# The order of x and y products at the start of a forward Fourier stage

### What does this kernel compute?

```python
v = h @ p_w + p_b                                   # 64 images, 64 x 64, 32 channels
v = transpose(v, (0, 3, 1, 2))
for i in range(4):
    x_ft = rfft2(v)                                 # only 12 x 12 low modes of two corners are used
    out_ft[:, :, :12, :12]  = einsum('bixy,ioxy->boxy', x_ft[:, :, :12, :12],  W1)
    out_ft[:, :, -12:, :12] = einsum('bixy,ioxy->boxy', x_ft[:, :, -12:, :12], W2)
    x1 = irfft2(out_ft)
    x2 = einsum('bcxy,cd->bdxy', v, w_w[i]) + w_b[i]
    v  = batch_norm(x1 + x2)                        # statistics over all images
    if i < 3: v = relu(v)
# then read out to one channel, an attention block and a mixture of experts of 64 wide rows
```

### What was edited?

The first y product stands behind x1 instead of x2. The list becomes x0 x1 | y0 x2 y1 x3 | x4 y2 x5 y3 | x6 y4 x7 y5 | y6 y7. Banks rotate with the position in the list, so the segment after the first one now starts with a y product, and y0 waits until all the transposes of x1 are done. ScalarE keeps three quarters of relu ahead of each y product's copies and one behind, now of chunk 2 around y0 and of chunk 3 around y1, and then does the four quarters of chunk 4 in one piece. SyncE's waits before loads name the new segment.

```diff
 FWD_FIRST = x_jobs(0) + x_jobs(1)
 FWD_PAIR = x_jobs(2) + y_jobs(0) + x_jobs(3) + y_jobs(1)
-FWD_SECOND = list(FWD_PAIR)
+FWD_SECOND = y_jobs(0) + x_jobs(2) + y_jobs(1) + x_jobs(3)
+FWD_THIRD = list(FWD_PAIR)
+FWD = (FWD_SECOND, FWD_THIRD, FWD_PAIR)
 FWD_LAST = y_jobs(0) + y_jobs(1)
...
-AFTER_X = (FWD_SECOND,)
+AFTER_X = (FWD_SECOND, FWD_THIRD)
 AFTER_XY = (FWD_PAIR, FWD_LAST)
...
-                            pe_done(fwd_pair(m, c // 2 - 2), FWD_PAIR, place(FWD_PAIR, "xd", 2 + c % 2, q, 1))
+                            pe_done(fwd_pair(m, c // 2 - 2), FWD[c // 2 - 2], place(FWD[c // 2 - 2], "xd", 2 + c % 2, q, 1))
                         load_forward(c, q)
...
-                if kind == "mix" and j == 0:
+                if kind == "mix" and j == 0 or seg is FWD_SECOND and j == 0:
                     return -1
...
                 for i in range(PAIRS - 1):
-                    run(FWD_PAIR if i else FWD_SECOND, fwd_pair(m, i), m, i)
+                    run(FWD[i], fwd_pair(m, i), m, i)
...
                 act.wait_ge(sc_ready, m + 1)
-                for c in range(3):
+                for c in range(2):
                     for q in range(4):
                         relu_forward(m, 0, c, q)
-                    if c == 1:
-                        for q in range(4):
-                            act.wait_ge(v_out[1][q], m * (16 * PAIRS) + 16 * PAIRS)
+                for q in range(4):
+                    act.wait_ge(v_out[1][q], m * (16 * PAIRS) + 16 * PAIRS)
                 for i in range(PAIRS - 1):
                     for c in range(2):
-                        last = 2 * i + 3 + c == CHUNKS
-                        for q in range(0 if last else 3):
-                            relu_forward(m, i, 3 + c, q)
+                        unit = 2 * i + (2 if i == 0 else 3) + c
+                        for q in range(3 if unit < CHUNKS else 0):
+                            relu_forward(m, 0, unit, q)
                         for hf in range(2):
-                            empty(FWD_PAIR, fwd_pair(m, i), place(FWD_PAIR, "yd", c, hf, 0), i)
-                        if not last:
-                            relu_forward(m, i, 3 + c, 3)
+                            empty(FWD[i], fwd_pair(m, i), place(FWD[i], "yd", c, hf, 0), i)
+                        if unit < CHUNKS:
+                            relu_forward(m, 0, unit, 3)
+                    if i == 0:
+                        for q in range(4):
+                            relu_forward(m, 0, 4, q)
                 run(FWD_LAST, fwd_pair(m, PAIRS - 1), PAIRS - 1, None)
```

More of the change, by code:

```diff
@@ L97 @@
 INV_LAST = inverse_jobs(0) + inverse_jobs(1, last=True)
-SEGS = (FIELD, FWD_FIRST, FWD_SECOND, FWD_PAIR, FWD_LAST, MIX, INV_FIRST, INV_PAIR, INV_LAST)
-AFTER_X = (FWD_SECOND,)
+SEGS = (FIELD, FWD_FIRST, FWD_SECOND, FWD_THIRD, FWD_PAIR, FWD_LAST, MIX, INV_FIRST, INV_PAIR, INV_LAST)
+AFTER_X = (FWD_SECOND, FWD_THIRD)
 AFTER_XY = (FWD_PAIR, FWD_LAST)
@@ L1273, in _ @@
                 for i in range(PAIRS - 1):
-                    run(FWD_PAIR if i else FWD_SECOND, fwd_pair(m, i), i)
+                    run(FWD[i], fwd_pair(m, i), i)
                 run(FWD_LAST, fwd_pair(m, PAIRS - 1), PAIRS - 1)
```

### What did one profiled run look like?

The page is one execution under the profiler, slowest core; times in us unless marked ns, Lnnn a source line. Parts: engine busy times, 40 slices in busy tenths (PEclk is TensorE's granted clock), DMA queues, the critical chain, the costliest instruction groups (busy, mean ns, idle before and its releaser), DMA issues.

```text
span 1682.1 us, 56018 instructions
## 1 busy us (share of the span) xinstructions
PE 1447.7 (86%) x23654; PEld 1094.4 (65%) x23654; DVE 1090.3 (65%) x1714; ACT 883.9 (53%) x1353; POOL 264.8 (16%) x143
## 2 busy tenths in 40 slices
PE   7889997688799993897999948887999879876998
PEld 6768885267687871575788734676878656755444
DVE  1348889673388886753588867734888925653555
ACT  2333333872576765743777748725777502223664
POOL 1010000870000005820100028501000003000000
PEclk9879998899699996996999978987999979676999
DMA  4015668974289999960699999633999992002541
GB/s 144 3 62 197 246 250 306 406 324 158 103 280 357 367 351 377 403 240 6 243 331 364 368 382 406 238 143 128 329 348 353 375 340 93 1 1 84 174 142 29
DMA packets 160172, 397.38 MB, mean 236 GB/s; under 512 B 12656, under 2 KB 15216, under 8 KB 146864
## 3 DMA queue, kind: packets, MB, share of 16 engines
q1 hardware_dynamic: 159920, 393.74, 63.5%
HBM read 266.70 MB, written 127.01 MB: 234 GB/s over the span
## 4 chain that ended last, share of the span: by engine, by line
PE 69%; DVE 11%; DMA 7%; issue 6%; ACT 5%; SPq 1%; POOL 1%; DVEq 0%; ACTq 0%; POOLq 0%
PE bank L716 12%; PE bank L730 12%; PE bank L677 11%; PE bank L692 6%; PE bank L740 4%; PE bank L707 4%; PE bank L787 3%; DMA u_scratch<-area_v 3%; PE bank L888 3%; PE bank L911 3%; ACT area_o L1001 2%; PE bank L735 2%; PE bank L656 2%; DVE area_pt L1189 2%; DVE stats L1154 2%
## 5 line engine op out<-in xcount | busy, mean ns | idle before, releaser
L716 PEld LDWEIGHTS bank<-gi,area_pt 96*64 96x64 f32 x4096 | 224.4, 138 | 53.0 <-issue 50.3
L716 PE MATMUL bank<-gi,area_pt 96*64 96x128 f32 x4096 | 239.1, 275 | 5.7 <-ACT area_pt L969 4.8
L1136 DVE COPY area_x<-bank 128x288 f32<-128x288 f32 (+1 forms) x128 | 73.3, 572 | 170.7 <-PE bank L677 109.6
L1154 DVE BATCH_NORM_STATS2 stats<-area_x 128x6 f32<-128x512 f32 x256 | 158.8, 679 | 2.7 <-ACT area_x L975 2.7
L1154 DVE BATCH_NORM_STATS2 stats<-area_v 128x6 f32<-128x512 f32 x256 | 158.9, 678 | 0.0
L1473 POOL COPY area_s<-area_o 128x1728 f32<-128x1728 f32 x28 | 45.6, 1629 | 714.0 <-PE bank L707 403.5
L1136 DVE COPY area_pt<-bank 96x384 f32<-96x384 f32 (+1 forms) x192 | 107.4, 594 | 63.8 <-PE bank L716 50.1
L1499 POOL TENSOR_SCALAR area_o<-area_o,scf 128x512 f32<-128x512 f32 x48 | 99.3, 2073 | 281.9 <-DVEq L1250 267.8
L975 ACT ACTIVATE area_v<-bank,wb_now 128x512 f32<-128x512 f32 x128 | 81.1, 685 | 117.3 <-PE bank L740 68.9
L975 ACT ACTIVATE area_x<-bank,wb_now 128x512 f32<-128x512 f32 x128 | 81.1, 684 | 112.8 <-PE bank L740 70.8
L730 PEld LDWEIGHTS bank<-fyi,area_x 64*128 64x128 f32 x2048 | 119.7, 188 | 31.1 <-issue 17.0
(11 more groups left out here) (193 smaller groups left out, 2554.5 us busy)
## 6 DMA issues: line engine op xcount, KB each, us to landing
area_v<-u_scratch SPq DMA_DIRECT2D x100, 1024.0 KB, 9.3
u_scratch<-area_v SPq DMA_DIRECT2D x60, 1024.0 KB, 8.0
u_scratch<-area_x SPq DMA_DIRECT2D x60, 1024.0 KB, 9.6
area_o<-u_scratch SPq DMA_DIRECT2D x57, 1024.0 KB, 10.9
area_x<-u_scratch SPq DMA_DIRECT2D x54, 1024.0 KB, 7.8
area_x<-comb_scratch SPq DMA_DIRECT2D x32, 512.0 KB, 5.2
area_s<-in_spec_w SPq DMA_DIRECT2D x4, 2304.0 KB, 9.5
area_v<-in_x_f SPq DMA_DIRECT2D x16, 256.0 KB, 4.9
```

What stands on the lines that cost most here:

```text
L716: mm = pe.matmul(ps[cols, k * P:(k + 1) * P], src[:, 4 * n + k, cols], gi[0:96, h * P:(h + 1) * P], start=True, stop=True)
L1136: return dve.tensor_copy(dst, src)
L1154: dve.bn_stats(stats[:, cols], outs(c, g, bq)).then_inc(stat_done, 1)
```

### What were the times without the change?

| what | value |
|---|---|
| time, median of 3 runs | 1686.64 us (1684.75 to 1692.93) |
| the profiled execution | 1683.85 us, span 1682.1 us |
| TensorE matmul busy | 1447.7 us (86%) |
| VectorE busy | 1090.3 us (65%) |
| ScalarE busy | 883.9 us (53%) |
| GpSimd busy | 264.8 us (16%) |
| chain that ended last | PE 69%, DVE 11%, DMA 7%, issue 6%, ACT 5% |
| y product (L677), share of that chain | 11% |
| busy TensorE / ScalarE, 657.0 to 677.7 us | 14.97 / 20.70 us of 20.70 |
| busy TensorE / ScalarE, 690.3 to 702.8 us | 11.37 / 9.55 us of 12.50 |

### Did it help?

Slower: a run takes 0.98% more time than it did.

| | kernel before | changed kernel |
|---|---|---|
| median of 6 runs | 1685.7 us (1683.82 to 1692.93) | 1703.43 us (1699.73 to 1705.31) |
| ratio, 95% interval | | 1.0098 [1.0073, 1.0122] |
| the profiled execution | 1683.85 us, span 1682.1 us | 1703.93 us, span 1702.1 us |
| TensorE matmul busy | 1447.7 us | 1459.4 us |
| VectorE, ScalarE busy | 1090.3, 883.9 us | 1089.4, 882.4 us |

The changed kernel is slower by 17.7 us, about 1%. VectorE and ScalarE do the same work in the same busy time. The profile counts 23654 TensorE matmul rows in both, and they take 11.7 us more of busy time. (Each matmul that the program writes in these stages is two rows: the 8 of an x group are x16, the 64 of a y product x128.)

What follows compares the result with a forecast made beforehand. ScalarE's relu was taken to bound each stage up to y0, then a repeating 12.5 us step of TensorE and VectorE. y2 starting 3.9 us later in three stages gave 11.7 us, forecast 1698.5 us, range 1690.5 to 1704.5 us.

Steps and rivals of the forecast that it cites:

- ScalarE's relu sets the pace: Forward stage up to the first y product: ScalarE's relu bounds it, 8.49 us for chunk 2's twelve blocks.
- y0 will start 4.2 us earlier: Front of the stage: y0 waits for the last transpose of x1, ending at 673.59 us, and starts 4.2 us earlier.
- the 7.4 us of the others: Each y product, in the repeating step of 12.5 us: 7.4 us on TensorE.
- the same gap: Between y0 and y1: 5.08 us of VectorE's copies and four transposes, unchanged, so y1 starts at about 686.1 us.
- that gap 13.2 us: End of y1 to y2: ScalarE's copies, last quarter of chunk 3 and 8.6 us for chunk 4, 13.2 us with y2's release.
- VectorE's end right under ScalarE's: Between y1 and y2: VectorE's twelve transposes at about 0.92 us end earlier than ScalarE's chain, after about 12.2 us.
- Loads and GpSimd's share of chunk 4: Chunk 4: loads start later, but GpSimd's copy of one quarter takes 2.08 us and should stay ahead of ScalarE.
- the old step of 12.5 us: From y2 on: the old order, 12.5 us from y product to y product, so the delay stays.
- the delay, 3.9 us a stage: Start of y2: 706.7 us instead of 702.81, 3.9 us later; three stages give 11.7 us.

Runs made afterwards that it cites:

- the smaller fill: Changed kernel plus six additional TensorE matmuls ahead of each x1 group and after each of the last four transposes before y0: 1699.32 us, ratio 1.0067.

### Why the time came out as it did, and where the prediction held

The change runs the first y product (y0) of each forward stage ahead of the third x product (x2). It made the kernel slower by 17.7 us, 1703.43 beside 1685.7 us.

**The main cause is the second x unit that now stands between y1 and y2.** In a steady step one x and one y product alternate, and VectorE's and ScalarE's work for that x runs partly under the y product (before the change VectorE was busy for 3.59 us and ScalarE for 4.49 us of the 7.41 us of y1 in the second stage). With y0 moved forward, x3 and x4 follow each other with no y product between them, and y2 starts 21.4, 20.6 and 21.3 us after y1, in place of 12.5 us: 25.7 us over the three stages. Against it stands a start of y0 that is 16.5 us earlier in all, of which 6.2 us were lost again because y0 itself took longer. In a kernel with ScalarE's and VectorE's work on that second unit cut down (ScalarE one block of three for chunk 4, VectorE half the columns of x3 and x4, the other outputs left out) the step took 14.6 us and the kernel 1684.9 us, beside 1686.4 us of the kernel before. Of the 8.6 us a stage, about 1.3 were ScalarE's (they went when two quarters of relu were moved ahead of the copies), 5.2 went when both were cut down as well, and 2.1 were left with nothing but TensorE's work between y1 and y2, 14.6 less 12.5. The 1.3 us are a mean of 1.6, 0.8 and 1.5 us, and hold some of the lower clock of the last x groups in the first and third stages. The 5.2 us are not separated by a run of their own into VectorE's and ScalarE's, but with the quarters moved ahead the last wait before y2 was for VectorE's twelfth transpose.

Point by point:

- *Up to the first y product ScalarE's relu sets the pace, and y0 will start 4.2 us earlier, when the last transpose of x1 is done.* The mechanism held: the chain of the changed kernel has transposes right up to y0. The size held in the second stage, from which it was read (4.4 us). In the others it was 6.4 and 5.7 us. In the first stage VectorE's first transpose came 4.7 us into the stage and TensorE waited 2.1 us for the last one of x1; in the second the first came 8.0 us into it and the wait was 4.3 us. The third had a late y0 before the change: 28.3 us into its stage, with its last x group at 1.96 us.
- *y0 takes the 7.4 us of the others, and y1 follows with the same gap, 4.2 us earlier.* This step failed: the sum had no term for the clock. The gap of 5.1 us was the same, but y0 took 10.1, 9.3 and 9.9 us, 6.2 us more than before in all. TensorE now waits for VectorE ahead of y0, and in the second stage its granted clock fell in that wait, to a mean of 0.68, with 0.78 over y0; in the third it was already at the lower level in the last group of x1, ahead of the wait. With the pauses within x1 and the wait behind it filled by additional matmuls the clock stayed at 1.00 (second stage), y0 took 7.2 to 7.4 us in all three, and y1 started 2.1 or 2.2 us earlier in each stage with the smaller fill. Which of the two places counts for more stays open.
- *The relu of chunk 4, in one piece between y1 and y2, makes that gap 13.2 us.* ScalarE's twelve blocks of chunk 4 did stand in the chain there. The gap was 13.1 us in the second stage, and 14.0 and 13.9 us in the others, where TensorE's last two x groups ran partly at the lower clock (1.69 and 1.95 us in the first stage, 1.83 and 1.80 us in the third, for a usual 1.09 us). VectorE's end right under ScalarE's was put at 12.2 us; with ScalarE's fourth quarters of chunks 2 and 3 moved ahead of its copies, so that VectorE came last, the gap was 12.4 us.
- *Loads and GpSimd's share of chunk 4 stay ahead.* They did: no wait of the gap ends with them in the chain, and ScalarE's twelve blocks of chunk 4 ran without a pause in all three stages (8.57 us each).
- *From y2 on the old step of 12.5 us keeps the delay, 3.9 us a stage and 11.7 us in all.* The steps behind y2 were unchanged to 0.2 us a stage. The delay was 5.0, 5.3 and 4.4 us, 14.7 us in all. The 3.0 us beyond the 11.7 are the slower y0 (6.2) and a longer step from y1 to y2 (25.7 for 24.3), less a y0 that started earlier than forecast (16.5 for 12.6) and the 0.7 us that the rest gave back. That the miss on y0's duration was in part covered by the miss on its start was luck. The rest of the difference between the medians, some 3 us, is not in the forward stages, and no run settles it: in profiles with unchanged work there the stretch from the end of stage 1 to the start of stage 2 varied between 238.8 and 242.1 us, and the one behind stage 3 between 566.9 and 569.6 us.

The forecast of 1698.5 us thus had the right sign and the right main cause, with the clock's part missing. It was 4.9 us short of 1703.43, and the delay of 11.7 us that it was made of was two thirds of the 17.7 us measured.

### What carries over to other kernels?

Moving one item of an alternating list forward leaves a doubled item somewhere behind it. Cost that place first, engine by engine, for all the engines that follow the list: here the item gave 5.5 us a stage at the front and took 8.6 us where the two met. An earlier start that puts a product behind pauses and a wait of TensorE can also have a price in its clock (here 2.1 us a stage), so the duration of the moved product must not be copied from its neighbours that run without them.

### What did the runs show of the hardware?

The granted clock also fell where TensorE had run x groups between short pauses. In the changed kernel's first stage they ran between pauses for ScalarE's relu, in the gap between y1 and y2. Its timeline for TensorE (in brackets the pause ahead):

```profile
348.35 1.09 PE L668 MATMUL bank<-area_o,gx 64*32 64x512 f32 x16 [1.20 <-ACT area_o L1003]
350.27 1.09 PE L668 MATMUL bank<-area_o,gx 64*32 64x512 f32 x16 [0.83 <-ACT area_o L1003]
352.54 1.69 PE L668 MATMUL bank<-area_o,gx 64*32 64x512 f32 x16 [1.18 <-ACT area_o L1003]
354.50 1.95 PE L668 MATMUL bank<-area_o,gx 64*32 64x512 f32 x16 [0.26 <-issue]
```

And the kernel before, first stage:

```profile
309.83 1.09 PE L666 MATMUL bank<-area_v,gx 64*32 64x512 f32 x16 [1.03 <-ACT area_v L1001]
311.95 1.96 PE L666 MATMUL bank<-area_v,gx 64*32 64x512 f32 x16 [1.03 <-ACT area_v L1001]
314.08 1.71 PE L666 MATMUL bank<-area_v,gx 64*32 64x512 f32 x16 [0.16 <-issue]
316.20 1.09 PE L666 MATMUL bank<-area_v,gx 64*32 64x512 f32 x16 [0.41 <-ACT area_v L1001]
```

The same group of 16 rows takes 1.09 us, then up to 1.96 us, then (in the kernel before) 1.09 us again, and no pause ahead of one is longer than 1.20 us. The mean granted clock over the four groups of the kernel before was 1.00, 0.51, 0.62 and 1.00. The groups of the kernel before start 2.1 us apart, slow or not, so its slow ones took up pauses and cost nothing; such groups cost where a y product follows at once, as behind the last of the changed kernel's. In other stages the same unchanged x groups fall on the lower level at different places, which makes differences below a microsecond a stage hard to assign.
